# The second row group's diagonal units of a four-layer graph kernel: folded, kept in SBUF and multiplied within the first sweep

**Trace summary.** One profiled execution on the slowest core, in us unless ns is written; L12 is line 12 of the kernel. 1 busy time (PEld: TensorE's weight loads), 2 busy tenths in 40 slices (PEclk: granted clock), 3 DMA queues, 4 the chain that ended last, 5 costly groups with the idle time before them and its releaser, 6 DMA issues.

```text
span 1079.7 us, 12995 instructions
## 1 busy us (share of the span) xinstructions
PE 1031.1 (95%) x4624; PEld 836.5 (77%) x4624; DVE 861.2 (80%) x1125; ACT 739.5 (68%) x1067; POOL 57.7 (5%) x46
## 2 busy tenths in 40 slices
PE   1499899999999999999999999999999999999997
PEld 1388787888888877777777888888888888888886
DVE  5696787897789978856688989869876964889897
ACT  3788578764476876737486788759756854787683
POOL 0111112010000000000000000000000000000000
PEclk9999999999999999999999999999999999999999
DMA  9999999975589977545567999879988975999992
GB/s 384 420 422 420 421 418 407 340 269 195 190 315 364 376 274 299 205 154 179 194 220 300 386 353 358 321 260 368 361 308 306 361 282 195 346 359 389 345 326 104
DMA packets 47439, 337.23 MB, mean 312 GB/s; under 512 B 5392, under 2 KB 5648, under 8 KB 6928
## 3 DMA queue, kind: packets, MB, share of 16 engines
q1 hardware_dynamic: 47376, 336.42, 81.9%
HBM read 334.30 MB, written 2.10 MB: 312 GB/s over the span
## 4 chain that ended last, share of the span: by engine, by line
PE 92%; DMA 5%; ACT 1%; DVE 1%; issue 0%; SPq 0%; ACTq 0%; DVEq 0%
PE acc L1239 52%; PE acc L1268 26%; DMA raw<-a_cols 5%; PE E L1135 3%; PE acc L1198 2%; PE E L1248 2%; PE E L1262 2%; PE E L1158 1%; PE E L1155 1%; PE acc L1220 1%; PE E L1120 1%; PE E L1162 1%; PE E L1145 1%; PE E L1161 1%; PE E L1106 1%
## 5 line engine op out<-in xcount | busy, mean ns | idle before, releaser
L1071 DVE TENSOR_TENSOR a_low<-raw,a_high 128x1024 fp32r<-128x1024 f32 x536 | 623.8, 1218 | 110.2 <-ACT a_high L768 86.6
L768 ACT CAST a_high<-raw 128x1024 fp32r<-128x1024 f32 x408 | 405.8, 1055 | 130.0 <-issue 65.6
L1239 PE MATMUL acc<-a_high,h_high 128*128 128x512 f32 x1240 | 393.8, 399 | 21.2 <-DVE h_low L943 18.1
L1239 PE MATMUL acc<-a_high,h_low 128*128 128x512 f32 x1240 | 386.8, 393 | 0.0
L1268 PE MATMUL acc<-a_low,h_high 128*128 128x512 f32 x1184 | 315.0, 390 | 0.0
L1239 PEld LDWEIGHTS acc<-a_high,h_high 128*128 128x128 f32 x1240 | 230.5, 189 | 73.4 <-DVE h_low L943 21.7
L1239 PEld LDWEIGHTS acc<-a_high,h_low 128*128 128x128 f32 x1240 | 231.7, 189 | 48.8
L1268 PEld LDWEIGHTS acc<-a_low,h_high 128*128 128x128 f32 x1184 | 221.6, 188 | 46.9 <-DVE a_low L1071 0.3
L766 ACT ACTIVATE a_high<-raw 128x1024 fp32r<-128x1024 f32 x128 | 134.7, 1056 | 51.6 <-issue 39.4
L613 POOL TENSOR_TENSOR rstd<-veps,mhalf 128x8 f32<-128x8 f32 x12 | 28.8, 2397 | 742.9 <-DVE veps L795 742.9
L754 ACT ACTIVATE raw<-raw 128x1024 f32<-128x1024 f32 x36 | 37.7, 1050 | 20.0 <-DMA raw<-a_cols 20.0
(11 more groups left out here) (120 smaller groups left out, 599.6 us busy)
## 6 DMA issues: line engine op xcount, KB each, us to landing
raw<-a_rows SPq DMA_DIRECT2D x204, 1024.0 KB, 5.0
raw<-a_cols SPq DMA_DIRECT2D x95, 1024.0 KB, 5.8
held<-a_rows SPq DMA_DIRECT2D x12, 1024.0 KB, 15.5
held<-a_cols SPq DMA_DIRECT2D x5, 1024.0 KB, 15.4
x<-x_in SPq DMA_DIRECT2D x4, 512.0 KB, 15.0
out<-x SPq DMA_DIRECT2D x3, 512.0 KB, 7.4
par<-params SPq DMA_DIRECT2D x1, 707.5 KB, 17.7
out<-x SPq DMA_DIRECT2D x2, 256.0 KB, 2.0
```

The source lines that it names most:

```text
L768: nc.scalar.copy(target, source).then_inc(act_half, 1)
L1071: nc.vector.tensor_tensor(low_in(unit)[:, bass.ts(jb, GC)], new[:, bass.ts(jb, GC)], a_high[:, h % HIGH, :].bitcast(F32), ALU.subtract).th ...
L1239: last = nc.tensor.matmul(acc[:, r.bank, bass.ts(c, BANK)], part[:, b, :], a_high[:, (JB * s + jb) % HIGH, bass.ts(c, BANK)], start=unit = ...
```

**Timings so far.**

| what | value |
|---|---|
| median of 3 runs | 1079.13 us (1078.84 to 1081.77) |
| profiled execution, its own time | 1082.57 us |
| its span | 1079.7 us |
| TensorE (PE) busy | 1031.1 us, 95% |
| VectorE (DVE) busy | 861.2 us, 80% |
| ScalarE (ACT) busy | 739.5 us, 68% |
| GpSimd (POOL) busy | 57.7 us, 5% |
| HBM traffic | 336.4 MB on the main queue, 312 GB/s over the span |
| mean granted TensorE clock | 0.995 |
| TensorE's idle time from 330 us on that ends with a wait | 1.4 us in 3 waits |

**Computes.**

```python
h = jnp.maximum(_layernorm(x, axis=-1), 0.0)
# layer 0: A_hat = adj + I; d = A_hat.sum(axis=1) ** -0.5
x = x + (d[:, None] * A_hat * d[None, :]) @ h @ W0.T + b0
h = jnp.maximum(_layernorm(x, axis=-1), 0.0)
x = x + gru_cell(relu((adj @ h) @ W_msg.T + b_msg), h, ...)
h = jnp.maximum(_layernorm(x, axis=-1), 0.0)
x = x + (adj / rowsum(adj)) @ h @ W_in + (adj.T / colsum(adj)) @ h @ W_out
h = jnp.maximum(_layernorm(x, axis=-1), 0.0)
# layer 3: A' = alpha * adj, with 1 - alpha added on the diagonal
x = x + relu((A' / rowsum(A')) @ h @ W3.T + b3)
```

**Patch.** Row group 1's four diagonal units get the treatment that group 0's have. They are no longer loaded as column-side tiles and summed on ScalarE or VectorE ("1S", "1V"): VectorE folds them ("1F"), they stay in their buffers, and they are split and multiplied for layer 0 within the sweep ("1D"). The fold of group 1 is not turned into row sums by eight narrow matmuls of its own, as that of group 0 is, but added by two fp32 matmuls (ones 128x128 against 512 columns of the fold) into the PSUM banks in which the row sums of the units "10" already collect. The sweep has 72 entries, where it had 68, with as many loads (64). Behind it the visit (1, 1, [L0]) is gone; the visit (1, 2, [L0, L1]) is split in two, (1, 2, [L0]) and (1, 2, [L1]), so the number of loads there is the same too. In the new order the "30" units come behind the last "1D". The held buffers are no longer fixed: any of the 11 may hold a folded unit. `fold` has two buffers, the start order of some steps moves by a unit or so, and one more memset runs on GpSimd at the start.

```diff
--- before.py
+++ after.py
@@ -29,23 +29,25 @@
 
 
 
-SWEEP_ORDER = ("0F 0F 0F 0S 0F 10 0S 0S 0S 0V 0S 0V 0D 1V 0V 0S 10 0D 0S 1S 0V 0V 0D 10 1S 0D 1S 10 20 1V 20 20 30 1S 30 1S 2S 1V 1S 20 1S 21 21 1V 21 2S 30 1V 30 2S 21 31 2V 31 2S 31 31 2V 2S 32 2V 3V 32 3S 32 3S 32 3S")
+SWEEP_ORDER = ("0F 0F 0F 0S 0F 10 0S 0S 0S 0V 0S 0V 0D 1F 0V 0S 10 0D 0S 1F 0V 0V 0D 10 1F 0D 1F 10 20 1V 1S 20 1S 20 1V 1D 1S 21 1S 1D 20 1V 21 1V 1D 21 2S 2S 2V 1D 30 30 21 30 2V 30 2S 31 31 2V 31 2S 31 32 2V 3V 32 3S 32 3S 3S 32")
 PARTS = ([(g, [k]) for g in range(2) for k in range(VU)] + [(2, [0, 1]), (2, [2, 3])] + [(3, [0, 1, 2, 3])])
 
 SUMS_ON = {"S": "rows by act", "V": "rows by dve", "F": "rows by fold"}
 HELD = VU
-
-
-def first_summed(i):
-
-    return i + ("%dF" % i in SWEEP_ORDER)
+WHOLE_ROWS = []
+FOLD_AT = (1, 1, 1, 1)
+
+
+def first_summed(i, k):
+
+    return i + ("%dF" % i in SWEEP_ORDER and (i, k) not in WHOLE_ROWS)
 
 
 def sweep():
 
     held = {i: list(range(VU)) for i in range(NG)}
     kept = {i: list(range(VU)) for i in range(NG)}
-    rest = {i: [(j, k) for k in range(VU) for j in range(first_summed(i), NG)] for i in range(NG)}
+    rest = {i: [(j, k) for k in range(VU) for j in range(first_summed(i, k), NG)] for i in range(NG)}
     shared = {(i, j): list(range(VU)) for i in range(NG) for j in range(i)}
     out = []
     for row, what in [(o[0], o[1:]) for o in SWEEP_ORDER.split()]:
@@ -61,7 +63,7 @@
     return out
 
 
-PASSES = [[(2, 2, [L0]), (3, 3, [L0]), (2, 3, [L0]), (1, 1, [L0]), (1, 3, [L0, L1]), (1, 2, [L0, L1]), (0, 3, [L0, L1]),
...
+PASSES = [[(2, 2, [L0]), (3, 3, [L0]), (2, 3, [L0]), (1, 2, [L0]), (1, 3, [L0, L1]), (1, 2, [L1]), (0, 3, [L0, L1]),
...
 
 
 def visits():
@@ -83,7 +85,8 @@
 for _p in (L0, L1, L2, L2T, L3):
     assert sorted((g, j, k) for g, j, k, ps, _ in LOADS if _p in ps) == ALL
 for _kind in ("rows", "cols"):
-    assert sorted((g, j, k) for g, j, k, _, sums in LOADS if sums.startswith(_kind)) == ALL
+    assert sorted((g, j, k) for g, j, k, _, sums in LOADS if sums.startswith(_kind)
+                  and ((g, k) not in WHOLE_ROWS or j != g or sums != SUMS_ON["F"])) == ALL
 COLUMNS_DONE = 1 + max(unit for unit, load in enumerate(LOADS) if load[4] == "cols")
 
 
@@ -97,6 +100,7 @@
 assert PART_END == sorted(PART_END)
 SHARED = [[u for u in range(SWEEP) if LOADS[u][0] == g and LOADS[u][4] == "rows"] for g in range(NG)]
 FOLDS = [[u for u in range(SWEEP) if LOADS[u][0] == g and LOADS[u][4] == SUMS_ON["F"]] for g in range(NG)]
+assert all(us[0] < FOLDS[g][-1] + FOLD_AT[g] <= us[-1] for g, us in enumerate(SHARED) if us and FOLDS[g])
 SHARED_END = [1 + max(us, default=-1) for us in SHARED]
 assert SHARED_END[1:] == sorted(SHARED_END[1:])
 SUMS_ENDED = [{how: sum(load[4] == how for load in LOADS[:end]) for how in SUMS_ON.values()} for end in PART_END]
@@ -104,19 +108,15 @@
 
 def slots():
 
-    out, used, held_by = [], [-1] * (RAW + HELD), [-1] * HELD
+    out, used, holds = [], [-1] * (RAW + HELD), [False] * (RAW + HELD)
     for unit, (g, j, k, products, sums) in enumerate(LOADS):
-        if sums == SUMS_ON["F"]:
-            out.append(RAW + k)
-        elif sums == "held":
+        if sums == "held":
             out.append(out[LOADS.index((g, j, k, [], SUMS_ON["F"]))])
+            holds[out[-1]] = False
         else:
-            kept = [u >= 0 and LOADS[u][4] == SUMS_ON["F"] for u in held_by]
-            spare = unit < SWEEP - VU and min(held_by) >= 0
-            free = list(range(RAW)) + [RAW + i for i in range(HELD) if spare and not kept[i]]
-            out.append(min(free, key=lambda s: used[s]))
-        if out[-1] >= RAW:
-            held_by[out[-1] - RAW] = unit
+            last = RAW + HELD if unit < SWEEP - VU else RAW
+            out.append(min((s for s in range(last) if not holds[s]), key=lambda s: used[s]))
+            holds[out[-1]] = sums == SUMS_ON["F"]
         used[out[-1]] = unit + (PRODUCT_LAG if products else 0)
     return out
 
@@ -222,20 +222,23 @@
 
 ROW_STATS_AT = (1, 2, 2, -2)
 ROW_COPY_AT = (18, 3, 2, 1)
-ROW_SPREAD_AT = (0, 3, 2, 1)
-ROW_BASE_AT = (3, 4, 4, 2)
-PART_SUM_AT = [3, 1, 1, 0, 3, 1, 2, 0, 0, 0, 1]
-PART_HIGH_AT = [0, 1, 2, 2, 5, 5, 2, 2, 2, 3, 3]
+ROW_SPREAD_AT = (1, 3, 2, 1)
+ROW_BASE_AT = (3, 5, 4, 2)
+PART_SUM_AT = [3, 1, 1, 0, 3, 1, 1, 0, 0, 0, 1]
+PART_HIGH_AT = [0, 1, 2, 2, 4, 5, 2, 2, 2, 3, 3]
 PART_LOW_AT = [2, 1, 2, 1, 1, 4, 2, 3, 3, 3, 3]
-ROW_BASE = [max(PART_END[FIRST_PART[g]] - 1, SHARED_END[g] + ROW_BASE_AT[g]) for g in range(NG)]
-PART_SUM = [max(PART_END[n] + PART_SUM_AT[n], ROW_BASE[g]) for n, (g, _) in enumerate(PARTS)]
+FULL_PART = [all((g, k) in WHOLE_ROWS for k in ks) for g, ks in PARTS]
+ROW_BASE = [(SHARED_END[g] if SHARED[g] else FOLDS[g][-1] + 1) + ROW_BASE_AT[g] for g in range(NG)]
+PART_SUM = [PART_END[n] + PART_SUM_AT[n] if FULL_PART[n] else max(PART_END[n] + PART_SUM_AT[n], ROW_BASE[g])
+            for n, (g, _) in enumerate(PARTS)]
+assert all(FULL_PART[n] or not any((g, k) in WHOLE_ROWS for k in ks) for n, (g, ks) in enumerate(PARTS))
 for _at in ([0] * len(PARTS), PART_HIGH_AT, PART_LOW_AT):
     assert sorted(range(len(PARTS)), key=lambda n: (PART_SUM[n] + _at[n], n)) == list(range(len(PARTS)))
-BIAS_AT = [SWEEP + at for at in (27, 27, 6, 12)]
+BIAS_AT = [SWEEP + at for at in (16, 8, 6, 7)]
 assert all(RESIDUAL_AT[p] <= STATS_AT[p][0] <= STATS_AT[p][1] for p in STATS_AT)
 assert all(ACT_NORM_AT[p][0] <= ACT_NORM_AT[p][1] for p in ACT_NORM_AT)
 assert all(BIAS_AT[g] > PART_SUM[LAST_PART[g]] + PART_LOW_AT[LAST_PART[g]] for g in range(NG))
-X_AFTER = (4, 1, 36, 38)
+X_AFTER = (4, 2, 36, 38)
 PARAMS_AFTER = 60
 SPAN = {L0: 3, L1: 10, L2: 4, L2T: 1, L3: 1}
 TAIL = 19
@@ -363,7 +366,7 @@
         tn = work[:, 0:GC]
         upd = work[:, GC:2 * GC]
         rrow = work[0:1, GC:2 * GC]
-        fold = ybuf[:, 0:GC]
+        fold = [ybuf[:, i * GC:(i + 1) * GC] for i in range(2)]
         msgT = y
         gate_r = sb("gate_r", [P, BANK])[:, :]
         gate_z, new_n = (upd[:, i * BANK:(i + 1) * BANK] for i in range(2))
...
@@ -914,10 +918,12 @@
                                           .rearrange("p a b -> p (a b)")).then_inc(row_copied, 1)
                 if unit == ROW_BASE[g]:
                     mine = bass.ts(g, GB)
-                    dve.wait_ge(fold_summed, sum(len(f) > 0 for f in FOLDS[:g + 1]))
-                    wait(dve, row_spread, g)
-                    nc.vector.tensor_copy(row_base[:, mine], row_sums(g)).then_inc(rows_saved, 1)
-                    assert not (FOLDS[g] and SHARED[g])
+                    whole = sum((g, k) in WHOLE_ROWS for k in range(VU)) * JB
+                    if SHARED[g]:
+                        wait(dve, row_spread, g)
+                    else:
+                        dve.wait_ge(fold_summed, 1)
+                    nc.vector.tensor_copy(row_base[:, mine][:, whole:], row_sums(g)[:, whole:]).then_inc(rows_saved, 1)
 
             def part_steps(n, unit):
 
@@ -926,10 +932,13 @@
                 if unit == PART_SUM[n]:
                     dve.wait_ge(act_summed, SUMS_ENDED[n][SUMS_ON["S"]])
                     dve.wait_ge(dve_summed, SUMS_ENDED[n][SUMS_ON["V"]])
-                    nc.vector.tensor_reduce(rsum[:, mine], rpart[:, mine, first_summed(g):NG], AX.X, ALU.add)\
+                    nc.vector.tensor_reduce(rsum[:, mine], rpart[:, mine, first_summed(g, ks[0]):NG], AX.X, ALU.add)\
                         .then_inc(part_summed, 1)
                     dve.wait_ge(part_summed, n + 1)
-                    dve.wait_ge(rows_saved, g + 1)
+                    if FULL_PART[n]:
+                        dve.wait_ge(consts, 5)
+                    else:
+                        dve.wait_ge(rows_saved, g + 1)
                     dve.wait_ge(sweep_var, 2 * g + 2)
                     nc.vector.scalar_tensor_tensor(out=dplus[:, mine], in0=rsum[:, mine], scalar=1.0, in1=row_base[:, mine],
                                                    op0=ALU.add, op1=ALU.add).then_inc(part_degree, 1)
@@ -1072,14 +1081,15 @@
                                                 a_high[:, h % HIGH, :].bitcast(F32), ALU.subtract).then_inc(dve_half, 1)
                 elif sums == SUMS_ON["F"]:
                     n = 2 * same_kind_before(unit)
+                    mine = fold[g % 2]
                     wait(dve, dve_folds, n)
                     if k == 0:
-                        wait(dve, fold_summed, sum(len(f) > 0 for f in FOLDS[:g]))
-                        nc.vector.tensor_copy(fold, new[:, 0:GC]).then_inc(dve_folds, 1)
+                        wait(dve, fold_summed, sum(len(f) > 0 for f in FOLDS[:g - 1]) if g > 1 else 0)
+                        nc.vector.tensor_copy(mine, new[:, 0:GC]).then_inc(dve_folds, 1)
                     else:
-                        nc.vector.tensor_tensor(fold, fold, new[:, 0:GC], ALU.add).then_inc(dve_folds, 1)
+                        nc.vector.tensor_tensor(mine, mine, new[:, 0:GC], ALU.add).then_inc(dve_folds, 1)
```

(24 more changed lines are left out.)

**Effect.** Change in run time: +0.39%.

The changed kernel took 1084.49 us (median of 5 runs, 1083.62 to 1084.61), the kernel before beside it 1079.54 us (5 runs, 1078.84 to 1081.77): a ratio of 1.0039, 95% interval 1.0028 to 1.0051. It is slower. Forecast was 1074.8 us with a range up to 1081.5.

The account below looks back on a forecast made before the run. It took TensorE as the bound nearly everywhere, running against a full DMA in the sweep. About 7 us of gains, less fold matmuls (1.2 us) and handover (about 1.3 us), were put at net about 4.5 us: 1074.8 us, range 1070.0 to 1081.5.

Parts of the forecast that it names:

- what moving the four units forward gives: In the sweep: some 11 us of TensorE work moved ahead of the dry place, together about 7 us gained.
- TensorE's stall of 3.1 us at 131 us: In the sweep, TensorE waiting for a split on ScalarE: the stall, 3.1 us, and its clock, 2.6 to 3.4 us, should go.
- 0.85 us at the sweep's end: At the sweep's end: waiting for the copied row sums is likely covered, giving 0.9 us and perhaps a little clock.
- the new handover: Row group 3 opens its PSUM buffer right behind group 1's last entry: TensorE waits for ScalarE's two copies, about 1.3 us.
- VectorE "off the path": In the sweep: ScalarE and VectorE split 8 more halves off the path; VectorE's 5.70 us of 8 leaves room.
- the fold's matmuls: Group 1's fold: two fp32 matmuls cost 1.2 us, estimated from other fp32 ones of that size.
- The way to the other side: In the sweep: VectorE delivers low parts late, handover idling drops the clock, stalls come two or three times: 1084 us; slower 0.18.

**Why the prediction was wrong.**

**The main cause.** The four folds of row group 1 put 9.2 us of work on VectorE between 43 and 75 us, where one reduction of 2.28 us had been, so that the low parts that TensorE needs there came late. With that folding cut to 2 columns and all else in place, the fp32 matmuls too, the ratio to the kernel before falls from 1.0039 (1.0028 to 1.0051) to 1.0002 (0.9993 to 1.0011), TensorE's 3.9 us of idling between 61 and 75 us are gone, and the DMA share there comes back from 0.75 and 0.68 to 1.0.

**Right in kind: what moving the four units forward gives.** The prediction put it at about 7 us: TensorE's stall of 3.1 us at 131 us, the lower clock behind it, and 0.85 us at the sweep's end. In the changed kernel neither stall occurs and the clock is 1.00 from 124 to 200 us; before, it was 0.90 and 0.67 between 124 and 140 us. At equal work TensorE is 8.5 us behind when the row sums of group 1 are spread, at 88 us, and 2.3 us behind at the first transposition of layer 1: it recovered 6.2 us, with the new handover's 1.2 already taken off. That is 7.4 us of gain in these two traces. It is a high figure: the kernel before was profiled in one of its longer executions, with a further fall of the clock (0.83 at 180 to 190 us). The timed runs put the changed kernel 4.2 us behind and not 2.3, and with the traced costs of 8.5 and 1.2 us that leaves a gain of about 5.5 us, an estimate.

**The step that failed: VectorE "off the path".** The sum had no term at all for VectorE's folding; of VectorE's new work it named only the eight halves to split, called them off the path, and gave its 5.70 us of 8 as the room. That window was 108 to 116 us. It bears on the splits, and for them the step held: in the changed kernel VectorE is busy 8.00 us of 8 in that window and TensorE does not stop. The folds stand between entries 13 and 26 of the order, which VectorE works on between 43 and 75 us. There, in the kernel before, it was busy 8.82, 8.37, 8.15 and 9.93 us of the four stretches of 10 us from 40 to 80 us. The diff shows the place, and the windows of that place belonged in the sum: three of the four folded units had cost VectorE nothing before. The price in the trace, up to 88 us: 3.9 us of idling, 2.0 us for the fold's fp32 matmuls and 1.5 us for the pairs behind them at the lower clock (2.4 us for two pairs, where two take 0.93); with 0.3 us of later start and about 0.8 us that is not itemised that is the 8.5 us. For all of this the prediction had 1.2 us.

**Wrong by place: the fold's matmuls.** They were counted by their length alone, 1.2 us, which is about right at the full clock (1.31 us measured with the folding cut down; 1.98 us in the changed kernel, at the lower clock for part of them). But they stand in TensorE's order ahead of the next unit, so they also made it wait 1.66 us for the last addition, with the lower clock behind it. Yet that wait is not a cost by itself: with the matmuls and the wait left out, and VectorE as late as in the changed kernel, the kernel took 1086.47 us, ratio 1.0061 (1.0046 to 1.0076). TensorE came 4.7 us earlier to the next point that hangs on VectorE, and stood there for 2.96 us, with the lower clock behind it. The loads were behind by then (DMA share 0.75 and 0.70); that they were so because VectorE frees the buffers that it reads late is read from the trace, not tested. Why this kernel gained nothing, and may even be slower than the changed one, is not settled: its one trace has three more falls of the clock, about 1.7 us each, than that of the changed kernel.

**Right in kind and size: the handover.** 1.3 us were forecast for row group 3 opening its PSUM buffer right behind group 1's last product; the trace has 1.21 us, and with one other unit put between them they vanish (ratio 1.0030 against 1.0039, intervals overlapping).

**The way to the other side was named, and came true in half.** It was: VectorE, with folds and splits added, delivers low parts late, the handover's idle time drops the clock again, and stalls like the old one come two or three times: 1084 us, at a chance of 0.18 for anything slower by over 0.3%. The first part is what happened. The rest is not: the clock stayed at 1.00 behind the handover, and the stalls were three short ones for low parts (1.41, 0.41 and 0.41 us) and one for the fold's end (1.66 us), which that passage did not have. That its 1084 us lies so near the measured 1084.49 us is luck in part.

**Is it the fold, or VectorE's load?** Both. With two reductions of 2.28 us between the folds given to ScalarE and the folds kept, two of the four stalls (1.41 and 0.41 us) vanish, so for these it is the queue's length, whichever work fills it; the ratio, 1.0023 (1.0013 to 1.0033), is not clear of the changed kernel's. The stall of 1.66 us stays, because the last two folds stand right ahead of the matmul that needs them. With the folding cut to 2 columns, the fold's matmuls left out and another unit put into the handover, all together, the ratio is 0.9973 (0.9961 to 0.9984): the new order as such is 2 to 4 us faster than the kernel before. By the ratios the folding on VectorE costs 4.0 us (1.0039 to 1.0002), which takes that back and more, and the fold's matmuls and the handover cost 3.1 us together (1.0002 to 0.9973).

The length of one fold addition was no surprise. The Trainium skill ("VectorE: DVE Perf Modes", the section on the TRN2 errata) gives (N + 151)/0.96 ns for an fp32 two-operand addition of N elements, an estimate of 1224 ns for 1024; the trace agrees, with 1218 to 1225 ns. It was the additions' number and place that went unpriced.

**What to carry to other kernels.**

Read an engine's room in the window in which the new instructions will be issued, not in the one whose stall they are to remove: here those lay some 30 to 70 us apart, and VectorE was busy 5.70 of 8 us in one and up to 9.93 of 10 in the others. If work moves to an engine that feeds the bottleneck, count it as on the path. A busy share under one is not enough to take it off: from 60 to 70 us VectorE was busy only 8.15 of 10 us before the change, but 1.45 us of the rest was one wait for ScalarE's high part of the state, which is as long in the changed kernel, and TensorE's longest stall for a low part (1.41 us) came there. When a wait is taken away and the engine behind it is late all the same, look for the next point that depends on that engine before counting the wait as gained.

**What the runs showed of the hardware.**

TensorE's clock also fell where TensorE had not stopped. In the run with row group 1's folding on VectorE cut to 2 columns, the trace has the 16 narrow matmuls of a spread (1.94 us, 1x1 outputs) and then, without idle time, wide pairs that take 1.05 us instead of 0.62:

```profile
82.05 1.94 PE L1125 MATMUL E<-ones,work 1*128 1x1 f32 x16
83.92 0.74 PE L1258 MATMUL acc<-a_high,h_high 128*128 128x512 f32 x2
84.50 0.72 PE L1258 MATMUL acc<-a_high,h_low 128*128 128x512 f32 x2
85.02 1.05 PE L1267 MATMUL E<-a_high,ones_r 128*128 128x512 f32 x2
85.87 1.05 PE L1258 MATMUL acc<-a_high,h_high 128*128 128x512 f32 x2
```

The granted clock was 0.83 over 80 to 90 us, so about 1.7 us were lost. Behind the same spread in the changed kernel (at 88.15 us) and in the kernel before (84.21 us) it stayed at 1.00, with the same 16 matmuls. Each kernel has three such spreads: the trace with the folding cut to 2 columns has a loss behind all three, that of the kernel before behind one (0.83 at 180 to 190 us), that of the changed kernel behind none. Such losses are as large as the differences between these kernels; only the timed runs, not single traces, tell them apart.
